# Macaron block on eight cores: the second light unit's convolution gets its SiLU in one ScalarE step, in a new hand-written order

## Chip, cores and metric

One Trainium2 chip, eight cores, one program launched on all of them. The time is device microseconds of the slowest core. Each core has five engines that run their own instruction streams and meet at semaphores: TensorE (PE; its weight loads are listed as PEld), VectorE (DVE), ScalarE (ACT), GpSimd (POOL) and SyncE (SP, which issues the DMAs).

## What is computed

Two sequences of 2048 tokens, 256 channels. A macaron block: half a feed-forward, a Mamba-2 mixer, half a feed-forward, each on a layer-normalised input and added to the stream.

```python
x = x + 0.5 * ffn(layernorm(x))          # hidden = sigmoid(x @ w1q.T) * (x @ w2q.T); hidden @ w3q.T
x = x + mixer(layernorm(x))
x = x + 0.5 * ffn(layernorm(x))

def mixer(h):
    z, xBC, dt = split(h @ W_in * mup)
    xBC = silu(conv_b + causal_conv4(xBC, conv_w))      # 768 channels: 512 of x, 128 of B, 128 of C
    dt = softplus(dt + dt_bias); dA = exp(-dt * exp(A_log))
    state = state * dA + (dt * x) B                     # per token, 64 heads
    y = state C + D * x
    g = y * silu(z); g = g * rsqrt(mean(g^2) + eps) * norm_w
    return g @ W_out
```

The weights w1, w2 and w3 are quantised to -1, 0 and 1 inside the kernel. Nothing of this is altered by the change.

## The kernel before

**Work of a core.** Four cores share a sequence. Every core computes one unit of 512 tokens of output ("own", unit 3, `OWN`) and, so that no core has to wait for another, recomputes the three units before it (units 0 to 2, "light") as far as the state that they leave: first feed-forward, layer norm, projections, convolution, decays, state. For the own unit it also does the gate z, the four output tiles of 128 tokens and the second feed-forward (passes 4 and 5, 256 tokens each).

**Order.** There is no planner in the kernel: `ORDER` (lines 87 to 161) is a list of steps for each of PE, DVE, ACT and POOL, and each engine runs its own list from front to back. A step waits on semaphores and then issues its instructions; whatever stands behind it on its engine waits with it. A step is written kind.unit.part. Those that matter here:

- `up`, `sig`, `hid`, `hhi`, `hlo`, `down`, `res` (lines 517 to 685): one slice of a feed-forward pass on PE, ACT, DVE, ACT, POOL, PE, and the residual on DVE. `hid` has two buffers, so `hid` of slice m waits for `hlo` of slice m - 2.
- `stats`, `aggr`, `var` (DVE), `pow` (POOL), `apply` (ACT): the layer norm, with F for a feed-forward and M for the mixer; then `T` or `t` (PE transposes), `xhi`, `xlo`, `xnlo` (split into two fp16 parts).
- `c.u.n` (PE line 724, then ACT line 805): the projection of channel block n of unit u, and the last tap with the bias. `conv.u.n.k` (DVE lines 988 to 1014): the other taps. `csig.u.n` (ACT line 891): see below. `silu.u.n` (POOL line 903): see below.
- `X`, `B` (PE transposes of the SiLU's results, lines 757 to 764), `w`, `xwl` (DVE), `ds` (PE line 770), `state` (DVE line 1051), `decay` (POOL): the state of a light unit. `dts.u.i` is the chain of softplus and decays in 18 small steps, `seg` its sums on PE and their Exp on ACT.
- `decays.0` to `decays.19` (PE line 1081, ACT line 1092): the own unit's decay factors, an fp16 matmul into one of two banks and an Exp out of it, so PE may be two of them ahead of ACT at most. `stack.0`, `stack.1` prepare their input.
- `z` (PE line 715, ACT line 809), and for the four tiles `xt`, `xdt`, `bg`, `g`, `btok`, `xb` (16 copies, ACT line 1237), `m`, `yst`, `yoff`, `xu`, `xw`, `sd`, `tds`, `s`, `diag`, `sum`, `y`, `gate`, `turn`, `out`, `fin`. `diag.t` needs `m.t` and `xb.t`; `yst.0` needs `state.2`, and `yst.t` needs `s` of the tile before.
- `keep.0`, `keep.1`, `keep.2` (line 576): 12, 9 and 4 matmuls of 256 columns whose result nobody reads. `bmask.0` to `bmask.3` (POOL line 1479): masks that the decays need much later. `dmat` (ACT line 1243), `w3last` (ACT line 1534): small preparations.

**The SiLU.** For a unit below `ONE_STEP` it takes two engines: ACT writes sigmoid(conv) to one of two buffers `csig`, and POOL multiplies. From `ONE_STEP` on, one ACT instruction with the function Silu does all of it in place. `silu_wait` (line 953) lets the readers wait for the engine that wrote the result. `ONE_STEP` is `PRE - 1`, so units 0 and 1 take two steps, and units 2 and 3 take one. An ACT function that isn't in the loaded table makes the compiler put an ACT_TABLE_LOAD ahead of it; Exp, Sigmoid and Silu each need a load here, and copies, squares and absolute values none.

```python
if u >= ONE_STEP:
    nc.scalar.activation(src, src, ACT.Silu).then_inc(silu_a, 1)
    return
if at >= 2:
    act.wait_ge(silu_l, at - 1)
nc.scalar.activation(csig[at % 2], src, ACT.Sigmoid).then_inc(csig_r, 1)
```

Of the kernel before, what the change touches and what calls it, by code (L numbers as in the profile page):

```python
# [199 lines left out]

ONE_STEP = PRE - 1


# [1438 lines left out]
```

## Time and profile before

| | |
|---|---|
| Time, median of 3 runs | 233.36 us (233.1 to 234.0) |
| Profiled execution, time | 233.31 us |
| Its span, slowest core (core 7) | 231.8 us; other cores 229.9 to 231.5 us |
| Granted TensorE clock, all cores | 0.996 to 1.000 |
| Busy, PE / DVE / ACT / POOL | 196.0 / 176.9 / 177.9 / 142.7 us |
| Chain that ended last | PE 60%, issue 11%, DVE 10%, POOL 6%, ACT 6%, DMA 5% |

A row of the timeline gives the start in us from the start of the span, the duration, the engine, the line of the kernel, the operation, what it writes and reads, and how many instructions are merged in it. In brackets stand the time that the engine sat idle before it, and who ended that. Instructions of an engine overlap a little, by some 0.1 us, so that rows that follow each other closely show no idle time. The table of stretches gives the busy time of each engine in each stretch, with the number of instructions. The table of waits gives total, number and longest.

### The profile page before, as it was taken

What the parts mean: (1) busy time and instruction counts of PE and PEld (TensorE: products, weight loads), DVE (VectorE), ACT (ScalarE), POOL (GpSimd) and SP (SyncE); (2) the same over time, 40 slices, a digit from 0 to 9 for tenths busy, and PEclk for the clock granted to TensorE, in tenths of its full rate; (3) what the DMA queues carried; (4) which work ended last, traced back from release to release, by engine and by line L of the source; (5) the groups of instructions that cost most, each with busy time, mean ns of one, the idle gap of its engine ahead of it and who ended that gap; (6) DMA issues with size and microseconds to landing.
All of it is one profiled execution on the core that took longest, in us unless ns stands there. A gap on an engine that the chain in (4) does not pass through costs nothing.

```text
span 231.8 us, 6105 instructions; the slowest of 8 cores (229.9 to 231.8 us)
## 1 busy us (share of the span) xinstructions
PE 196.0 (85%) x1889; PEld 124.8 (54%) x1889; DVE 176.9 (76%) x417; ACT 177.9 (77%) x356; POOL 142.7 (62%) x167
## 2 busy tenths in 40 slices
PE   0039889999999989889679778789998989799994
...
DMA packets 9456, 7.47 MB, mean 32 GB/s; under 512 B 4752, under 2 KB 8528, under 8 KB 9424
## 3 DMA queue, kind: packets, MB, share of 16 engines
...
q14 instruction: 16, 0.13, 0.2%
...
## 4 chain that ended last, share of the span: by engine, by line
PE 60%; issue 11%; DVE 10%; POOL 6%; ACT 6%; DMA 5%; SPq 0%; DVEq 0%; ACTq 0%; POOLq 0%
PE bank L537 17%; PE bank L571 9%; DMA dec<-w2T_in 5%; PE bank L724 3%; PE bank L1182 3%; PE bank L1081 3%; PE bank L701 3%; PE bank L1219 2%; PE bank L715 2%; POOL shared L675 2%; PE bank L1159 2%; DVE xc_light L1006 2%; PE bank L1149 2%; PE bank L580 2%; PE bank L1196 2%
## 5 line engine op out<-in xcount | busy, mean ns | idle before, releaser
L537 PE MATMUL bank<-shared,w12T 128*128 128x512 f16 x176 | 41.4, 379 | 1.5 <-DVE shared L660 1.4
L1006 DVE SCALAR_TENSOR_TENSOR xc_light<-bank,cw,xc_light 128x509 f32<-128x509 f32 (+2 forms) x45 | 33.5, 745 | 0.5 <-issue 0.2
L675 POOL TENSOR_TENSOR shared<-shared 128x512 f16<-128x512 f32 (+1 forms) x24 | 28.6, 1195 | 4.4 <-ACT shared L669 4.3
L724 PE MATMUL bank<-xnT,wi 128*128 128x512 f16 x126 | 29.8, 379 | 1.7 <-DVE seam L979 1.6
L537 PEld LDWEIGHTS bank<-shared,w12T 128*128 128x128 f16 x176 | 16.8, 98 | 19.3 <-issue 2.4
L571 PE MATMUL bank<-w3T,shared 128*128 128x256 f16 (+1 forms) x192 | 24.0, 272 | 0.2 <-POOL shared L675 0.2
L660 DVE SCALAR_TENSOR_TENSOR shared<-bank,shared 128x512 f32<-128x512 f32 (+1 forms) x24 | 16.4, 684 | 7.9 <-ACT shared L651 5.6
L571 PEld LDWEIGHTS bank<-w3T,shared 128*128 128x128 f16 (+1 forms) x192 | 18.4, 97 | 6.4 <-issue 1.5
L1237 ACT ACTIVATE XB<-xdt 32x128 f32<-32x128 f32 x64 | 19.6, 307 | 2.3 <-PE bank L1182 1.6
L724 PEld LDWEIGHTS bank<-xnT,wi 128*128 128x128 f16 x126 | 11.9, 98 | 14.4 <-issue 3.1
L487 POOL TENSOR_TENSOR rstdF<-vepsF,mhalf 128x4 f32<-128x4 f32 (+2 forms) x7 | 6.2, 886 | 20.3 <-DVE vepsF L478 20.3
L651 ACT ACTIVATE shared<-bank 128x512 f32<-128x512 f32 (+1 forms) x24 | 14.2, 591 | 5.7 <-PE bank L537 5.5
L669 ACT ACTIVATE shared<-shared 128x512 f16<-128x512 f32 (+1 forms) x24 | 14.6, 622 | 2.8 <-DVE shared L660 2.8
L1355 POOL TENSOR_TENSOR xu<-xdt,dec 128x512 f32<-128x512 f32 x12 | 16.7, 1420 | 0.0
L461 DVE BATCH_NORM_STATS2 statsF<-x 128x6 f32<-128x256 f32 x20 | 7.2, 411 | 10.9 <-DMA x<-x_in 10.6
L805 ACT ACTIVATE xc_light<-bank,cb,cw 128x509 f32<-128x509 f32 x15 | 11.5, 767 | 4.0 <-PE bank L724 2.9
L587 PE MATMUL bank<-wsum,ones 128*128 128x1 f32 x6 | 1.4, 302 | 14.5 <-ACT zs L1527 14.5
L907 POOL TENSOR_TENSOR xc_light<-xc_light,g 128x512 f32<-128x512 f32 x10 | 12.7, 1271 | 0.8 <-ACT g L901 0.6
L1006 DVE SCALAR_TENSOR_TENSOR xc<-bank,cw,xc 128x509 f32<-128x509 f32 (+2 forms) x18 | 12.6, 739 | 0.2
L942 POOL TENSOR_TENSOR dt_e<-dts,expA 128x256 f32<-128x256 f32 x3 | 2.2, 733 | 16.1 <-DVE dts L936 16.0
L1290 DVE TENSOR_TENSOR M<-shared,Gd 128x2048 f32<-128x2048 f32 x4 | 10.3, 2580 | 2.2 <-ACT shared L1092 1.5
L537 PE MATMUL bank<-xnT,w12T 128*128 128x256 f16 x88 | 11.3, 272 | 0.6 <-DVE xnT L636 0.5
...
## 6 DMA issues: line engine op xcount, KB each, us to landing
...
```

Of the source, the lines that this page charges most:

```text
L537: ins = nc.tensor.matmul(dst[0:n, :], w12T[:, k, col:col + n], xsplit[f][j][:, k, 0:pass_tokens(f)], start=(k == 0 and j == 0), stop=(k == ...
L571: ins = nc.tensor.matmul(dst, hsplit[f // SPLIT][j][0:n, m, at:at + P], w3T[0:n, m, :], start=(m == 0 and j == 0 and t % 2 == 0), stop=(m ...
L651: nc.scalar.activation(dst, src, ACT.Sigmoid, scale=1.0 / XS).then_inc(sig_ready, 1)
L660: nc.vector.scalar_tensor_tensor(out=dst, in0=src, scalar=HS, in1=factor, op0=ALU.mult, op1=ALU.mult).then_inc(hid_ready, 1)
L669: nc.scalar.activation(high, src, ACT.Copy).then_inc(hhi_ready, 1)
L675: nc.gpsimd.tensor_tensor(low, src, high, ALU.subtract).then_inc(hlo_ready, 1)
L724: ins = nc.tensor.matmul(dst[:], wi16[jw][:, k, col:col + P], xnT[:, jx, k, :], start=(i == 0), stop=(i == len(PRODUCTS) - 1))
L805: nc.scalar.activation(dst[:, TAPS - 1:], src[:, TAPS - 1:], ACT.Identity, scale=cw[:, n, TAPS - 1:TAPS], bias=cb[:, n:n + 1]).then_inc(ci ...
L907: nc.gpsimd.tensor_tensor(dst, dst, csig[at % 2], ALU.mult).then_inc(silu_l, 1)
L1006: ins = nc.vector.scalar_tensor_tensor(out=dst[:, shift:], in0=src[:, 0:UNIT - shift], scalar=cw[:, n, tap:tap + 1], in1=dst[:, shift:], o ...
L1237: ins = nc.scalar.activation(XB[q * BLK:(q + 1) * BLK, c, :, q * HP:(q + 1) * HP], xdt[t % 2][c * BLK:(c + 1) * BLK, q * P:(q + 1) * P].re ...
L1355: ins = nc.gpsimd.tensor_tensor(by_head(xu[:, i, :]), src, heads_bc(dec[:, U_1 + i, t, :]), ALU.mult)
```

## The change

`ONE_STEP` becomes `PRE - 2`. Unit 1's five `csig` steps are now Silu on ACT, in place, and the five POOL steps `silu.1.0` to `silu.1.4` are gone from the list. All four lists are written anew. Besides many small exchanges of neighbours:

- PE: `wsum.0 keep.0 keep.1 wsum.1 T.0.0` instead of `wsum.0 wsum.1 keep.0 T.0.0`, with `keep.2` alone behind T.0.1. `decays.16` to `decays.19`, `z.3.2` and `bg.0` now stand ahead of `ds.2.0`; `z.3.2`, `z.3.0`, `z.3.1` and `B.2.0` stand ahead of `X.2.3`.
- POOL: `bmask.0` and `bmask.1` stand behind `hlo.3.5` instead of between `hlo.3.1` and `hlo.3.5`; `pow.M.2` ahead of `hlo.3.2`.
- ACT: `dmat` moves from behind `seg.1.0` to `hhi.2.5`; `decays.16` and `decays.17` ahead of `csig.2.4`; `w3last` to the end of the list; `apply.M.2` ahead of unit 1's `csig`.
- DVE: `hid.3.5` ahead of `conv.1.0.0`; `dts.1.16` three steps of unit 1's convolution earlier; `xwl.2.2` and `xwl.2.3` right ahead of `xdt.0`; `y.2`, `gate.2` and `fin.1` with the second feed-forward's first statistics ahead of `m.3`.

```diff
     "tensor": parsed("""
-        wsum.0 wsum.1 keep.0 T.0.0 T.0.1 keep.1 keep.2 wsum.2 up.0.0 up.0.1 up.0.2 T.1.0 up.0.3 T.1.1 up.0.4
...
-        c.3.4 decays.6 decays.7 decays.8 decays.9 decays.10 decays.11 decays.12 decays.13 seg.2.0 decays.14
-        decays.15 X.2.0 z.3.0 X.2.1 X.2.2 c.3.5 ct.2.0 decays.16 X.2.3 B.2.0 z.3.1 xt.0 decays.17 ds.2.0 bg.0
-        decays.18 decays.19 skipx.0 tds.0 xt.1 yst.0 yoff.0 z.3.2 xt.2 bg.1 diag.0 yst.1 yoff.1 tds.1 turn.0
-        skipx.1 z.3.3 bg.2 diag.1 yoff.2 yst.2 out.0 skipx.2 bg.3 xt.3 diag.2 turn.1 tds.2 out.1 yst.3 skipx.3
-        turn.2 yoff.3 diag.3 T.4.0 out.2 T.4.1 turn.3 up.4.0 up.4.1 out.3 up.4.2 tt.0 up.4.3 up.4.4 down.4.0
...
+        wsum.0 keep.0 keep.1 wsum.1 T.0.0 T.0.1 keep.2 wsum.2 up.0.0 up.0.1 up.0.2 T.1.0 up.0.3 T.1.1 up.0.4
...
+        decays.6 decays.7 c.3.4 decays.8 decays.9 decays.10 decays.11 decays.12 decays.13 seg.2.0 decays.14
+        decays.15 X.2.0 decays.16 ct.2.0 decays.17 X.2.1 decays.18 c.3.5 decays.19 X.2.2 z.3.0 B.2.0 z.3.1 z.3.2
+        X.2.3 xt.0 bg.0 ds.2.0 xt.1 tds.0 yst.0 yoff.0 xt.2 skipx.0 bg.1 diag.0 yst.1 xt.3 z.3.3 tds.1 yoff.1
+        turn.0 skipx.1 bg.2 diag.1 yst.2 yoff.2 out.0 skipx.2 tds.2 turn.1 bg.3 diag.2 out.1 turn.2 yoff.3 yst.3
+        skipx.3 diag.3 T.4.0 out.2 T.4.1 turn.3 up.4.0 out.3 up.4.1 up.4.2 tt.0 up.4.3 up.4.4 down.4.0 tt.1
...
     "vector": parsed("""
...
-        res.2 stats.M.2 aggr.M.2 w.0 xwl.0.0 hid.3.3 xwl.0.1 xwl.0.2 xwl.0.3 hid.3.4 conv.1.0.0 conv.1.0.1
-        conv.1.0.2 conv.1.0.3 conv.1.1.0 var.M.2 conv.1.1.1 hid.3.5 conv.1.1.2 conv.1.1.3 conv.1.2.0 conv.1.2.1
-        conv.1.2.2 conv.1.2.3 res.3 dts.1.8 stats.M.3 aggr.M.3 dts.1.9 dts.1.10 var.M.3 dts.1.11 conv.1.3.0
-        dts.1.12 conv.1.4.0 dts.1.13 conv.1.3.1 conv.1.4.1 conv.1.3.2 conv.1.3.3 conv.1.4.2 dts.1.15 dts.1.16
-        conv.1.4.3 state.0 xnlo.3.0 xnlo.3.1 w.1 xwl.1.1 xwl.1.0 dts.3.0 dts.3.1 xwl.1.2 conv.2.0.0 xwl.1.3
...
-        xwl.2.1 xwl.2.0 ct.2.0 xwl.2.2 conv.3.5.0 xwl.2.3 conv.3.5.1 conv.3.5.2 conv.3.5.3 xdt.0 state.2 g.0 m.0
-        xdt.1 t2.0 t1.0 g.1 s.0 xdt.2 y.0 gate.0 m.1 t2.1 t1.1 g.2 ms.0 s.1 y.1 gate.1 t2.2 m.2 t1.2 g.3 xdt.3
-        fin.0 ms.1 m.3 y.2 s.2 gate.2 fin.1 stats.F.4 aggr.F.4 var.F.4 t1.3 t2.3 y.3 xlo.4.0 gate.3 ms.2 xlo.4.1
...
+        hid.3.2 res.2 stats.M.2 aggr.M.2 hid.3.3 var.M.2 w.0 xwl.0.0 xwl.0.1 xwl.0.2 hid.3.4 xwl.0.3 hid.3.5
+        conv.1.0.0 conv.1.0.1 conv.1.0.2 conv.1.0.3 conv.1.1.0 conv.1.1.1 conv.1.1.2 conv.1.1.3 conv.1.2.0
+        conv.1.2.1 conv.1.2.2 conv.1.2.3 res.3 stats.M.3 dts.1.8 aggr.M.3 dts.1.9 var.M.3 dts.1.10 dts.1.11
+        conv.1.3.0 conv.1.4.0 dts.1.12 conv.1.4.1 dts.1.13 conv.1.3.1 dts.1.15 conv.1.3.2 dts.1.16 conv.1.3.3
+        conv.1.4.2 conv.1.4.3 state.0 xnlo.3.1 xnlo.3.0 w.1 xwl.1.0 dts.3.0 xwl.1.2 dts.3.1 xwl.1.1 conv.2.0.0
...
+        conv.3.4.2 w.2 conv.3.4.3 ct.2.0 xwl.2.0 conv.3.5.0 conv.3.5.1 xwl.2.1 conv.3.5.2 conv.3.5.3 xwl.2.2
+        xwl.2.3 xdt.0 g.0 state.2 xdt.1 m.0 t2.0 t1.0 xdt.2 g.1 s.0 y.0 gate.0 m.1 t2.1 t1.1 xdt.3 s.1 g.2 ms.0
+        y.1 gate.1 t2.2 m.2 t1.2 ms.1 fin.0 s.2 g.3 y.2 gate.2 fin.1 stats.F.4 aggr.F.4 var.F.4 m.3 t1.3 t2.3
...
     "scalar": parsed("""
...
-        hhi.3.4 c.1.1 dts.1.2 dts.1.3 dts.1.4 hhi.3.5 c.1.2 csig.1.0 dts.1.5 dts.1.6 dts.1.7 csig.1.1 c.1.3
-        B.0.0 apply.M.2 c.1.4 csig.1.2 t.2.0 t.2.1 apply.M.3 csig.1.3 t.3.0 csig.1.4 t.3.1 seg.1.0 dmat dt.2.0
...
-        decays.10 decays.11 decays.12 decays.13 seg.2.0 decays.14 decays.15 csig.2.4 z.3.0 csig.3.0 csig.3.1
-        c.3.5 csig.3.2 csig.3.3 B.2.0 z.3.1 csig.3.4 csig.3.5 decays.16 decays.17 w3last decays.18 btok.0
-        decays.19 xb.0 z.3.2 btok.1 xb.1 sqr.0 btok.2 z.3.3 gt.0 xb.2 sqr.1 gt.1 btok.3 xb.3 gt.2 apply.F.4
...
+        c.1.0 hhi.3.5 c.1.1 dts.1.2 dts.1.3 dts.1.4 c.1.2 dts.1.5 apply.M.2 dts.1.6 dts.1.7 B.0.0 csig.1.0 c.1.3
+        csig.1.1 c.1.4 t.2.0 csig.1.2 apply.M.3 t.2.1 t.3.0 csig.1.3 t.3.1 csig.1.4 seg.1.0 dt.2.0 dt.3.0 c.2.0
...
+        c.3.4 decays.12 decays.13 decays.14 decays.15 seg.2.0 decays.16 decays.17 csig.2.4 c.3.5 csig.3.0
+        csig.3.1 csig.3.2 csig.3.3 z.3.0 csig.3.4 B.2.0 csig.3.5 z.3.1 decays.18 decays.19 btok.0 xb.0 z.3.2
...
+        hhi.5.3 w3last hhi.5.4 sig.5.5
     """),
     "gpsimd": parsed("""
...
-        xnlo.1.1 hlo.3.1 bmask.0 hlo.3.2 dts.1.0 hlo.3.3 dts.1.1 hlo.3.4 bmask.1 hlo.3.5 silu.0.4 silu.1.0
-        pow.M.2 silu.1.1 pow.M.3 silu.1.2 dts.1.14 xnlo.2.0 xnlo.2.1 dts.1.17 silu.1.3 bmask.2 bmask.3 dts.2.0
-        silu.1.4 dts.2.1 dts.2.14 decay.1 dts.2.17 decay.2 xw.0 xu.0 sd.0 xu.1 sum.0 xw.1 sd.1 xu.2 sum.1 xw.2
...
+        xnlo.1.1 silu.0.3 pow.M.2 hlo.3.2 hlo.3.3 dts.1.0 dts.1.1 hlo.3.4 hlo.3.5 silu.0.4 bmask.0 bmask.1
+        pow.M.3 dts.1.14 dts.1.17 xnlo.2.0 xnlo.2.1 bmask.2 dts.2.0 dts.2.1 bmask.3 dts.2.14 decay.1 dts.2.17
...
-ONE_STEP = PRE - 1
+ONE_STEP = PRE - 2
```

## Rows read from the trace of the kernel before

**Rows 1.** Page: the span, the engines' busy time, and PE's busy tenths in 40 slices.
```profile
span 231.8 us, 6105 instructions; the slowest of 8 cores (229.9 to 231.8 us)
PE 196.0 (85%) x1889; PEld 124.8 (54%) x1889; DVE 176.9 (76%) x417; ACT 177.9 (77%) x356; POOL 142.7 (62%) x167
PE   0039889999999989889679778789998989799994
```

**Rows 2.** Stretches: length, busy us of PE, PEld, DVE, ACT, POOL; clock, DMA share, GB/s.
```profile
84.00:99.00 15.00, 13.15 (x109) 7.85 (x107) 12.65 (x30) 11.56 (x19) 12.54 (x13) 1.00 0.01 2
99.00:122.00 23.00, 18.11 (x158) 11.84 (x157) 21.41 (x60) 20.46 (x35) 20.14 (x22) 1.00 0.01 2
122.00:142.00 20.00, 16.70 (x82) 8.27 (x79) 19.37 (x53) 17.26 (x39) 7.97 (x8) 1.00 0.01 1
142.00:157.00 15.00, 12.47 (x96) 7.85 (x95) 14.84 (x38) 13.49 (x24) 3.52 (x4) 1.00 0.01 2
```

**Rows 3.** Timeline of the head, ACT and PE; last, a PE row at 112 us.
```profile
15.21 2.07 ACT L500 ACTIVATE xn_ffn<-x,shiftF,rstdF 128x256 f32<-128x256 f32 x4 [0.27 <-POOL shiftF L489]
...
15.50 2.72 PE L580 MATMUL bank<-identf 128*128 128x256 f16 x12
18.01 1.75 PE L701 MATMUL bank<-identf,xn_ffn 128*128 128x128 f32 x8
19.59 1.58 PE L580 MATMUL bank<-identf 128*128 128x256 f16 x13
...
111.90 1.06 PE L701 MATMUL bank<-identf,xn_mixer 128*128 128x128 f32 x8 [1.91 <-ACT xn_mixer L500]
```

**Rows 4.** Groups of POOL instructions by line: products of the SiLU, mask selects.
```profile
L907 POOL TENSOR_TENSOR xc_light<-xc_light,g 128x512 f32<-128x512 f32 x10 | 12.7, 1271 | 0.8 <-ACT g L901 0.6 <-POOL causal L1433 0.2
L1433 POOL TENSOR_SCALAR_AFFINE_SELECT blk_mask<-blk_mask 128x1024 f16<-128x1024 f16 x8 | 10.3, 1284 | 1.1
```

**Rows 5.** Waits of DVE from 84 to 123 us.
```profile
DVE wtok L1032 <- ACT ldec L815: 1.3, 1, 1.3
...
DVE shared L660 <- POOL shared L675: 0.7, 1, 0.7
```

**Rows 6.** Timeline of ACT: the diagonals of D, and a pair of decays.
```profile
122.01 1.27 ACT L1247 ACTIVATE Dmat<-identf,dcol 128x128 f32<-128x128 f32 x4
...
150.29 1.09 ACT L1092 ACTIVATE shared<-bank 128x512 f32<-128x512 f32 x2 [0.35 <-PE bank L1081]
```

**Rows 7.** Timeline of ACT at the start of the output tiles.
```profile
164.91 1.28 ACT L1092 ACT_TABLE_LOAD   x1
166.20 1.08 ACT L1092 ACTIVATE shared<-bank 128x512 f32<-128x512 f32 x2
167.17 0.41 ACT L1536 ACTIVATE w3last<-w3T 64x256 f32<-64x256 f16 x1
...
168.88 5.08 ACT L1237 ACTIVATE XB<-xdt 32x128 f32<-32x128 f32 x16
```

**Rows 8.** Timeline of PE there: a gate projection, the last light state.
```profile
160.62 1.46 PE L715 MATMUL bank<-wi,xnT 128*128 128x512 f16 x6
...
162.79 3.60 PE L770 MATMUL bank<-M,lB 128*128 128x512 f32 x8
```

**Rows 9.** Timeline of DVE there: xdt.0, state.2, m.0.
```profile
164.08 0.68 DVE L1272 TENSOR_TENSOR xdt<-bank,dts 128x512 f32<-128x512 f32 x1
166.57 0.69 DVE L1056 TENSOR_TENSOR S<-S,bank 128x512 f32<-128x512 f32 x1 [1.81 <-PE bank L770]
...
169.25 2.29 DVE L1290 TENSOR_TENSOR M<-shared,Gd 128x2048 f32<-128x2048 f32 x1 [1.50 <-ACT shared L1092]
```

**Rows 10.** Timeline around tile 3: xu.3 on POOL, m.3 on DVE, yst.3 on PE.
```profile
195.59 5.19 POOL L1355 TENSOR_TENSOR xu<-xdt,dec 128x512 f32<-128x512 f32 x3
195.64 3.17 DVE L1290 TENSOR_TENSOR M<-shared,Gd 128x2048 f32<-128x2048 f32 x1 [0.73 <-PE bank L1182]
...
200.15 1.06 PE L1149 MATMUL bank<-S,xc 128*32 128x512 f32 x8 [1.26 <-DVE S L1324]
```

More of the change, by code:

```diff
@@ L126 @@
-        fin.0 ms.1 m.3 y.2 s.2 gate.2 fin.1 stats.F.4 aggr.F.4 var.F.4 t1.3 t2.3 y.3 xlo.4.0 gate.3 ms.2 xlo.4.1
-        fin.2 stats.F.5 aggr.F.5 var.F.5 ms.3 hid.4.0 hid.4.1 fin.3 stats.F.6 aggr.F.6 var.F.6 hid.4.2 xlo.5.0
-        hid.4.3 hid.4.4 xlo.5.1 hid.4.5 hid.5.0 hid.5.1 hid.5.2 hid.5.3 hid.5.4 hid.5.5 res.4 res.5
+        hid.0.0 hid.0.1 stats.F.2 aggr.F.2 var.F.2 hid.0.2 quant.2 hid.0.3 hid.0.4 winorm stats.F.3 aggr.F.3
+        hid.0.5 var.F.3 hid.1.0 hid.1.1 hid.1.2 res.0 stats.M.0 hid.1.3 aggr.M.0 hid.1.4 var.M.0 hid.1.5 setup
@@ new lines @@
+        conv.2.2.0 dts.3.11 conv.2.1.3 dts.3.12 conv.2.2.1 dts.3.13 conv.2.3.0 dts.3.14 conv.2.2.2 dts.3.15
+        conv.2.2.3 dts.3.16 dts.2.8 dts.3.17 conv.2.3.1 conv.2.4.0 conv.2.3.2 dts.2.9 conv.2.3.3 dts.2.10
+        stack.1 conv.2.4.1 dts.2.11 conv.3.0.0 conv.2.4.2 dts.2.12 conv.3.0.1 dts.2.13 conv.2.4.3 conv.3.1.0
+        conv.3.0.2 conv.3.1.1 dts.2.15 conv.3.2.0 conv.3.1.2 conv.3.3.0 dts.2.16 conv.3.2.1 conv.3.0.3
+        conv.3.3.1 conv.3.2.2 state.1 conv.3.2.3 conv.3.4.0 conv.3.1.3 conv.3.3.2 conv.3.4.1 conv.3.3.3
```

77 lines of the change are left out of this document (37 added, 40 removed).

## The prediction, made before the changed kernel ran

> **What bounds the kernel now.** I read the page first [rows 1]. PE is busy for 85% of the span, POOL for 62%, and the change takes work from POOL alone: a product is 1.27 us [rows 4], unit 1 has five of the ten, so 6.4 us of POOL go. On ACT a Sigmoid becomes a Silu over the same 128x512 elements, and the order of the functions Exp, Sigmoid and Silu along ACT's new list changes as often as along the old one, so no table load is added. The first question is then where POOL's time is anybody's time. PE's slices [rows 1] show the program in parts: it is full from about 30 to 84 us (feed-forward passes 0 to 2), has gaps from 84 to 152 us (convolutions and light units), and is full again at the start of the output tiles. In the part with gaps the table of stretches [rows 2] shows who is full instead: DVE with 21.4 of 23 us and 19.4 of 20 us, and 14.8 of 15 us ahead of the tiles. POOL is nearly full only from 84 to 122 us (32.7 of 38 us), and there DVE is idle for 15.00 - 12.65 = 2.35 us (84 to 99 us) and 1.6 us (99 to 122 us). So POOL's queue can cost no more than those idle times, and the rest of the effect must come from the new order. The waits of DVE [rows 5] name two of them: 0.7 us of a `hid` for POOL's `hlo`, which stood behind a mask part (two selects of 1.28 us [rows 4], and a fill), and 1.3 us of `w.1` for ACT's Exp of `seg.1.0`.
>
> **The parts of the change.** The profiled execution took 233.3 us, with a span of 231.8 us [rows 1] and 1.5 us around it, and the median of the runs shown is 233.4 us, so the sum is made against 233.3. A minus is a gain.
>
> (a) Head. Today T.0.0 starts at 18.01 us behind `keep.0`, 12 matmuls in 2.72 us, although the normalised tokens that it needs were ready at 15.21 + 2.07 = 17.28 us [rows 3]. In the new list both long keep groups run ahead of `wsum.1`, while PE would wait for the second weight matrix. T.0 then starts 0.7 us earlier at most; `xlo` also needs DVE, which quantises meanwhile, so I take -0.4, and -0.7 as the end. The other end is the clock. A keep matmul took 2.72 / 12 = 0.23 us in `keep.0` and 1.58 / 13 = 0.12 us behind T.0 [rows 3]: first the 1.2 GHz level, then the 2.4 GHz one, and the rise came by 19.59 us, 4.1 us after PE had begun to work without a break. In the new list the 21 matmuls (21 x 0.23 = 4.8 us) run early, then PE stands idle until about 17.3 us, does T.0 and four keeps, and stands again until `up.0.0`. If the level is the low one at `up.0.0`, 4.1 us of matmuls do half the work: +2.1 is the upper end. I take the gain, since PE was idle for 1.91 us ahead of the eight transposes at 111.90 us and did them in 1.06 us, against 1.75 us for the eight at 18.01 us, so an idle time of that length left the level where it was. The Trainium skill speaks against this part (TensorE: Matmul & The Clock Gate, "What's actually happening"): its default state is the throttled one and only activity releases it, so keep matmuls that end early buy less; by that rule alone the part would be +2.1 instead of -0.4, and it has a rival of its own below.
>
> (b) 30 to 84 us. PE is full [rows 1] and its work is the same; `quant.2` moves behind `hid.0.2`, and only `down.0.0` waits for it. 0; ends -0.7 and +0.7, the wait of a `hid` in rows 5 taken as the size of a new or lost wait.
>
> (c) 84 to 99 us. Without the mask parts among them `hlo.3.2` to `hlo.3.5` come as soon as ACT has rounded, and `hid.3.5` stands ahead of `conv.1.0.0` and fills what was idle time. All that can be had is DVE's 2.35 us [rows 2]. I take half, -1.2, since only 0.7 of it is put down to POOL [rows 5] and the rest to PE and ACT, whose order changes less. Ends -2.4 and 0. The mask parts cost nothing where they go: behind `hlo.3.5` POOL's next urgent step is `pow.M.3`, which waits for DVE's statistics of unit 3, behind nine convolution taps. If that cover is gone, `pow.M.3` is late by at most a part, 2 x 1.28 = 2.6 us and the fill.
>
> (d) 99 to 122 us. Removing the products takes POOL out of the path from `csig.1.3` to X.1.0 and from `csig.1.4` to B.1.0, 1.27 us each; DVE is what those transposes wait behind, so by itself 0. `dts.1.16` stands one tap earlier, which moves the Exp of `seg.1.0` forward against `w.1`. But that Exp now follows unit 1's last Silu and still has its 1.28 us table load [rows 7] between. I take -0.8 of the 1.3 us [rows 5]; ends -1.3 and 0.
>
> (e) 122 to 164 us. DVE is full [rows 2], so what (a), (c) and (d) gain moves all of it forward, if ACT and PE follow. `dmat` (1.27 us [rows 6]) leaves ACT here. Against that, a pair of decays goes round PE and ACT in 1.09 + 0.35 = 1.44 us [rows 6], and the new list has one pair more ahead of `csig.2.4`; on PE `z.3.2` (1.46 us [rows 8]) now stands ahead of X.2.3, which feeds `xwl.2.3`, behind which `xdt.0` is queued on DVE. Ends 0 and 1.46 + 1.44 = +2.9. I take +1.0: in the last 15 us PE has 15.00 - 12.47 = 2.5 us and ACT 1.5 us of idle time [rows 2], and with `dmat` gone that covers two thirds of it.
>
> (f) Start of the tiles. Today ACT does the load, `decays.16` and 17 (1.08 us), `w3last` (0.41 us) and then `decays.18`, for which it waits 0.17 us, all ahead of `xb.0`, which runs from 168.88 to 173.96 us [rows 7]; `diag.0` comes after it, and `m.0` has waited 1.50 us for the last decay [rows 9]. 1.08 + 0.41 + 0.17 = 1.66 us leave this path, and -1.7 is the end. On the other side `ds.2.0` is fed later: `xwl.2.3` is now DVE's last step ahead of `xdt.0`, so `state.2` comes about 0.2 + 3.60 us [rows 8] after `xdt.0` starts, against 166.57 - 164.08 = 2.49 us today [rows 9]: +1.3 is the end for `yst.0`. I take -1.0, because `diag.0` needs `xb.0` and `m.0`, but not `state.2`. `w3last` goes to the end of ACT's list, where ACT waits for DVE between two `hhi`; 0, and +0.4 if it doesn't fit.
>
> (g) Tiles 1 to 3. Today `m.3` (3.17 us) stands ahead of `y.2` and `s.2` on DVE, and PE waits 1.26 us for the state ahead of `yst.3` [rows 10]; DVE itself was idle for 0.73 us ahead of `m.3`. With `y.2`, `s.2` and `gate.2` first, up to 1.26 + 0.73 = 2.0 us go: the end is -2.0. What is late next is `xu.3` on POOL, which ends at 195.59 + 5.19 = 200.78 us, and `m.3` itself, which is now queued behind `fin.1` and three steps of statistics. Upper end +0.5, a third of such a queue. I take -0.8.
>
> Sum: -0.4 + 0 - 1.2 - 0.8 + 1.0 - 1.0 - 0.8 = -3.2, so 233.3 - 3.2 = **230.1 us**.
>
> **The rivals.** *The clock* (a): up.0.0 to up.0.3 start at the 1.2 GHz level. Against it stand the transposes at 112 us; for it, that the two idle times lie close together here, with little work between. 230.1 + 0.4 + 2.1 = 232.6 us.
>
> *POOL's time was hidden anyway*: DVE is full in both lists, (c) and (d) only move its idle time to another place, and the tiles run behind PE, which is full at their start [rows 1]. Then only (a) is left: 232.9 us. For it speaks that DVE's total doesn't change; against it, that rows 5 name waits whose cause goes.
>
> *PE's order ahead of X.2.3 becomes the bound* (slower). Place: `z.3.0`, `B.2.0`, `z.3.1`, `z.3.2`, X.2.3 on PE, while DVE holds `xdt.0` behind `xwl.2.3`. Price: the +2.9 of (e). The ping-pong of the decays then also swallows (c) and (d), because ACT and not DVE sets the time at 142 to 157 us, and `diag.0` gets nothing from (f): 233.3 - 0.4 + 2.9 - 0.8 = 235.0 us. It decides against the change from (e) = +2.2 on, where (a), (f) and (g) are used up. For it: PE was without idle time there already [rows 1]. Against it: the 2.5 us that PE idles before.
>
> *The change doesn't do what it says* would be a further table load, at 1.28 us [rows 7]; the lists show none, so it gets no chance of its own.
>
> **How the numbers follow.** Forecast 230.1 us: 0.61; its own spread, from half to one and a half times each term, is some 228 to 232 us. Clock, 232.6: 0.10. Hidden anyway, 232.9: 0.15. Slower, 235.0: 0.14. What a measurement of this kernel can tell from no change is about 0.5%, 1.2 us, so faster is below 232.2 us and slower above 234.5 us. Faster: 0.57 + 0.04 + 0.03 = 0.64; slower: 0.13; the same: 0.23. The range reaches from 227.8 us, where (c), (d), (f) and (g) come in nearly whole, to 234.4 us, which leaves out most of the slower rival; I leave out 0.06 below and 0.13 above.
>
> **What would show it.** (a): the first `up` starts 0.4 us earlier, with matmuls as short as before; matmuls of twice the length are the clock's rival. (c): POOL without masks between the `hlo` of pass 3, and DVE's idle time from 84 to 99 us at half of 2.35 us. (d): `w.1` waits 0.5 us instead of 1.3 us. (e): `xdt.0` starts at 164.1 - 1.4 = 162.7 us; a wait of `xwl.2.3` for X.2.3 on PE is the slower rival. (f): `xb.0` ends 2.4 us earlier, at 171.6 us. (g): PE's wait ahead of `yst.3` is gone, and `diag.3` waits for `m.3`. The prediction is wrong if DVE shows the same idle time between 84 and 122 us as before, or if `xdt.0` is not earlier than today.

## The result, and the profile after

The changed kernel takes 240.25 us (239.67 to 240.71); the kernel before took 233.55 us beside it. The ratio is 1.0285 (95% interval 1.0254 to 1.0316): slower by 6.7 us, where 230.1 us was forecast and the range ended at 234.4 us.

The page of the changed kernel (slowest core, number 5), to be read against [rows 1]:

```profile
span 238.7 us, 6090 instructions; the slowest of 8 cores (234.0 to 238.7 us)
PE 200.7 (84%) x1889; PEld 125.6 (53%) x1889; DVE 172.2 (72%) x417; ACT 178.2 (75%) x356; POOL 137.6 (58%) x162
PE   0168898999699998888977889789998999978994
PEclk9995899999799999999999999999999999999998
```

POOL lost its five products (x167 to x162, 142.7 to 137.6 us), as it should. PE has the same 1889 matmuls but is busy for 4.7 us more, and the clock row dips in slice 4 (18 to 24 us) and slice 11 (60 to 66 us). Where the time went, by start times of steps in DVE's timeline (before: core 7, after: core 5, the slowest of each):

| step | before | after | later by |
|---|---|---|---|
| quant.1 | 17.41 | 18.12 | 0.7 |
| hid.0.1 | 25.80 | 27.93 | 2.1 |
| res.1 | 62.62 | 68.61 | 6.0 |
| res.2 | 88.42 | 95.61 | 7.2 |
| res.3 | 107.50 | 115.00 | 7.5 |
| w.1 | 122.30 | 128.73 | 6.4 |
| xdt.0 | 164.08 | 171.30 | 7.2 |
| end of span | 231.8 | 238.7 | 6.9 |

So 6.0 of 6.9 us are lost before 69 us, in the part that the forecast put at -0.4 (a) and 0 (b). The table of stretches there (columns as in [rows 2]) on core 5, and under it on core 4, the fastest:

```profile
20.00:22.00 2.00, 1.06 (x6) 0.69 (x5) 1.86 (x5) 0.59 (x2) 0.00 (x0) 0.50 0.95 283
22.00:24.00 2.00, 2.00 (x6) 0.73 (x5) 1.55 (x11) 0.00 (x0) 0.09 (x1) 0.50 0.74 217
60.00:62.00 2.00, 0.22 (x2) 0.00 (x0) 1.92 (x2) 2.00 (x5) 0.00 (x0) 1.00 0.00 0
62.00:64.00 2.00, 1.82 (x13) 1.57 (x14) 0.00 (x0) 2.00 (x6) 0.34 (x1) 0.76 0.00 0
64.00:66.00 2.00, 2.00 (x8) 1.23 (x7) 0.69 (x1) 2.00 (x5) 1.93 (x2) 0.50 0.00 0
```
```profile
22.00:24.00 2.00, 2.00 (x10) 0.78 (x8) 1.50 (x9) 0.60 (x1) 1.23 (x1) 1.00 0.57 138
60.00:62.00 2.00, 2.00 (x16) 1.35 (x15) 0.00 (x0) 2.00 (x5) 1.40 (x2) 1.00 0.00 0
```

The granted clock (the number behind POOL's busy time) is 0.50, the 1.2 GHz level, in two places on core 5. Low clock came in one or both places on every core: at some point of 16 to 26 us on cores 1, 3, 4, 5 and 6, at 58 to 66 us on 0, 1, 2, 3, 5 and 7. The profiled execution of the kernel before shows 1.00 on all eight cores as far as 226 us. At the head that number has to be read beside the length of the matmuls: it also stands at 1.00 where the keeps of [rows 3] still take 0.23 us each, and it shows the low level only after a first fall. What counts there is the first `up`: the 16 matmuls of up.0.0 and up.0.1 take 3.61 us on all eight cores before. Timelines of core 5 in the second place, PE, ACT, POOL and DVE in turn, and last the POOL row of the kernel before, core 7:

```profile
62.18 0.63 PE L702 MATMUL bank<-identf,xn_mixer 128*128 128x128 f32 x4 [1.96 <-ACT xn_mixer L501]
64.83 2.69 PE L538 MATMUL bank<-shared,w12T 128*128 128x512 f16 x8
...
59.95 2.08 ACT L501 ACTIVATE xn_mixer<-x,shiftM,rstdM 128x256 f32<-128x256 f32 x4 [1.92 <-POOL shiftM L490]
...
55.89 1.02 POOL L488 TENSOR_TENSOR rstdM<-vepsM,mhalf 128x4 f32<-128x4 f32 x1
57.05 2.81 POOL L490 TENSOR_TENSOR shiftM<-nmeanM,rstdM 128x4 f32<-128x4 f32 x1
...
57.14 1.13 DVE L1598 TENSOR_SCALAR wo<-wo,nw 128x256 f32<-128x256 f32 x4
58.19 1.61 DVE L855 SCALAR_TENSOR_TENSOR wi<-xc,wi_scale,wi 128x1344 f16<-128x1344 f32 x1
...
51.88 0.20 POOL L489 TENSOR_TENSOR shiftM<-nmeanM,rstdM 128x4 f32<-128x4 f32 x1
```

Read backwards: eight `up` matmuls take 2.69 us (1.89 us where the clock is 1.00), after PE stood for 1.96 us for the transpose t.0.0, which waits for ACT's `apply.M.0`, which waits 1.92 us for POOL's `shiftM`. That is a product of 128x4 numbers. It took 2.81 us and ended at 59.86 us, just behind DVE's wilo.0 (58.19 + 1.61 = 59.80 us); in the kernel before it takes 0.20 us. Both numbers are the same on all eight cores. Two moves of the new order bring this about: DVE's `setup` (the last part of it is `wo`) now stands right ahead of wilo.0, and POOL's pow.M.0 stands behind hlo.1.3, make.3 and hlo.1.4 instead of ahead of hlo.1.3.

### The profile page after: what moved, and what is told of

Its sections match the earlier page's. It is cut to its first block, busy times and chain, and to the rows that moved or that the text cites. A ratio compares the mean times of both kernels' runs of the same rounds, so it can differ in the third digit from the quotient of the medians.

```text
span 238.7 us, 6090 instructions; the slowest of 8 cores (234.0 to 238.7 us)
## 1 busy us (share of the span) xinstructions
PE 200.7 (84%) x1889; PEld 125.6 (53%) x1889; DVE 172.2 (72%) x417; ACT 178.2 (75%) x356; POOL 137.6 (58%) x162
## 4 chain that ended last, share of the span: by engine, by line
PE 50%; issue 15%; DVE 14%; ACT 9%; POOL 6%; DMA 4%; DVEq 1%; ACTq 0%; SPq 0%; POOLq 0%
PE bank L538 13%; PE bank L572 7%; PE bank L725 4%; DMA x<-x_in 4%; PE bank L1183 3%; PE bank L1082 3%; PE bank L1220 2%; PE bank L765 2%; PE bank L716 2%; DVE xc_light L1007 2%; PE bank L702 2%; POOL rstdF L488 2%; PE bank L771 2%; ACT xn_ffn L501 1%; PE bank L1150 1%
## 5 line engine op out<-in xcount | busy, mean ns | idle before, releaser
L538 PE MATMUL bank<-shared,w12T 128*128 128x512 f16 x176 | 43.6, 397 | 1.3 <-DVE shared L637 0.9
L676 POOL TENSOR_TENSOR shared<-shared 128x512 f16<-128x512 f32 (+1 forms) x24 | 27.7, 1163 | 7.4 <-ACT shared L670 7.4
L538 PEld LDWEIGHTS bank<-shared,w12T 128*128 128x128 f16 x176 | 17.4, 102 | 21.3 <-issue 6.2
L572 PE MATMUL bank<-w3T,shared 128*128 128x256 f16 (+1 forms) x192 | 24.8, 276 | 0.6 <-POOL shared L676 0.4
L488 POOL TENSOR_TENSOR rstdF<-vepsF,mhalf 128x4 f32<-128x4 f32 (+2 forms) x7 | 9.6, 1377 | 19.7 <-DVE vepsF L479 18.8
L725 PEld LDWEIGHTS bank<-xnT,wi 128*128 128x128 f16 x126 | 11.9, 97 | 15.7 <-issue 4.0
L1356 POOL TENSOR_TENSOR xu<-xdt,dec 128x512 f32<-128x512 f32 x12 | 12.6, 1079 | 2.3 <-PE bank L1160 2.3
L771 PE MATMUL bank<-M,lB 128*128 128x512 f32 x24 | 10.9, 598 | 1.4 <-DVE seam L980 1.1
L501 ACT ACTIVATE xn_ffn<-x,shiftF,rstdF 128x256 f32<-128x256 f32 x20 | 10.6, 592 | 1.9 <-POOL shiftF L490 1.9
L661 DVE SCALAR_TENSOR_TENSOR xc_light<-bank,xc_light 128x256 f32<-128x256 f32 (+1 forms) x12 | 5.1, 423 | 9.3 <-ACT xc_light L652 6.3
## 6 DMA issues: line engine op xcount, KB each, us to landing
xu<-w3T_in SPq DMA_DIRECT2D x1, 640.0 KB, 10.6
```

The source lines that it names most:

```text
L488: nc.gpsimd.tensor_tensor(rstd[:, cols], veps[:, cols], mhalf[:, cols], ALU.pow).then_inc(ln_pow[kind], 1)
L501: ins = nc.scalar.activation(xn[:, t, :], X[:, unit, t, :], ACT.Identity, scale=rstd[:, t:t + 1], bias=shift[:, t:t + 1])
L538: ins = nc.tensor.matmul(dst[0:n, :], w12T[:, k, col:col + n], xsplit[f][j][:, k, 0:pass_tokens(f)], start=(k == 0 and j == 0), stop=(k == ...
L572: ins = nc.tensor.matmul(dst, hsplit[f // SPLIT][j][0:n, m, at:at + P], w3T[0:n, m, :], start=(m == 0 and j == 0 and t % 2 == 0), stop=(m ...
L661: nc.vector.scalar_tensor_tensor(out=dst, in0=src, scalar=HS, in1=factor, op0=ALU.mult, op1=ALU.mult).then_inc(hid_ready, 1)
L676: nc.gpsimd.tensor_tensor(low, src, high, ALU.subtract).then_inc(hlo_ready, 1)
```

## The experiments

Each is compared with the kernel before on the same chip (233.0 to 233.4 us).

**The change alone (e1).** The old lists, without `silu.1.0` to `silu.1.4` on POOL:

```diff
-ONE_STEP = PRE - 1
+ONE_STEP = PRE - 2
```

> The change without the new order: the four lists of the kernel before, only without the five products of unit 1 on POOL, and ACT's five steps of unit 1 do the whole SiLU. Theory (the new order of the first 75 us costs, the SiLU in one step costs nothing and its gain is hidden behind DVE, which is full from 99 to 164 us): 233.2 us, between 232.4 and 234.2. Rival (the SiLU step on ACT costs, by a table load or by a wait of what reads the results): 236 us or more. A gain of the size forecast (3 us) from the freed POOL alone would be 230 us.

234.02 us, ratio 1.0031 (1.0008 to 1.0054). Nothing is gained, a little is lost. From the start of w.1 to that of dts.3.17 DVE takes 16.93 us (15.42 before), and the clock is low at some point of 128 to 136 us on seven cores and at 112 to 116 us on the eighth.

**How far back the old order must reach (e2, e3, e4).** Each engine's list begins as before, up to what the kernel before had done at 62 us (e2) or 40 us (e3); in e4 only PE's first six steps are the old ones:

```diff
-PE: wsum.0 keep.0 keep.1 wsum.1 T.0.0 T.0.1
+PE: wsum.0 wsum.1 keep.0 T.0.0 T.0.1 keep.1
```

> The changed kernel, but each engine's list begins as in the kernel before, as far as that kernel had come at 62 us; behind that the new order. Theory (the whole loss is made ahead of 75 us; behind it the new order is worth about nothing, since on the core without low clock the result was 3.5 us late at res.2 and 3.5 us late at res.5): 233.0 us, between 231.5 and 234.5. Rival (the later part of the new order costs too and the low clock only goes with it): 237 us or more.

233.9 us, 1.0025 (1.0012 to 1.0038), clock 1.00 on all cores as far as 226 us.

> As the run to 62 us, but the order of the kernel before ends at 40 us, so the first up matmuls, the keeps and quant.2 stand as before, and the new order of 40 to 75 us (t.0.0 on PE ahead of up.2.2, setup, res.0 and POOL's pow.M.0) is in. Theory (two separate losses, at the first ups and near 60 us): the second stays, PE idles near 59 us and the granted clock falls to 0.5 to 0.9 at 60 to 66 us; 237 us, between 235.5 and 238.5. Rival A (the second loss is only the lateness of the first): 233 us and a clock of 1.00 at 60 us. Rival B (the first loss is made up later, only the second counts): 239.5 us.

237.15 us, 1.0158 (1.0126 to 1.0190). The clock is low at 58 to 64 us on cores 1, 2, 3 and 5, nowhere else before the end; the other four stay at 1.00 and have spans of 232.1 to 233.7 us against 235.1 to 235.7 us.

> The changed kernel with the first six steps of PE's list as in the kernel before (wsum.0 wsum.1 keep.0 T.0.0 T.0.1 keep.1), nothing else. Theory (the early keeps let the clock fall ahead of up.0.0): granted clock 1.00 at 20 to 26 us on all cores, the first up matmuls at 0.22 us instead of 0.43 us, hid.0.1 2 us earlier on the cores that were late; the loss near 60 us stays: 238 us, between 236.8 and 239.2. Rival (the place of the keeps does not set the clock, the thin work between the first ups does): the low clock at 20 to 24 us stays and the time is 240 us.

238.82 us, 1.0244 (1.0223 to 1.0265), and 1.00 at the head on all cores, with the first 16 `up` matmuls in 3.61 us. All three came out as the theory had it: the loss lies ahead of 62 us, and 240.25 - 238.82 = 1.4 us of it is the place of the keeps. That size is loose: by the ratios it is 1.0 us, and the two intervals just overlap.

**The early keeps in the kernel before (e11)**, the edit of e4 the other way round:

> The kernel before with one thing of the change: the first six steps of PE's list (wsum.0 keep.0 keep.1 wsum.1 T.0.0 T.0.1). Theory (early keeps leave PE idle ahead of up.0.0 and the clock is low there on some cores): granted clock 0.50 at 18 to 24 us on at least two of the eight cores, up matmuls of 0.43 us there, and 234.8 us, between 233.8 and 236.5, as the slowest core counts. Rival (the clock at the head depends on the later order too): 233.3 us with a clock of 1.00.

234.39 us, 1.0050 (1.0032 to 1.0068). Five of the eight cores have the low clock between 14 and 25 us. PE's timeline of core 3:

```profile
13.62 1.48 PE L580 MATMUL bank<-identf 128*128 128x256 f16 x10
14.93 0.28 PE L587 MATMUL bank<-wsum,ones 128*128 128x1 f32 x2
17.08 1.59 PE L701 MATMUL bank<-identf,xn_ffn 128*128 128x128 f32 x8 [1.87 <-ACT xn_ffn L500]
18.47 1.06 PE L580 MATMUL bank<-identf 128*128 128x256 f16 x4
19.32 0.42 PE L587 MATMUL bank<-wsum,ones 128*128 128x1 f32 x2
21.02 7.01 PE L537 MATMUL bank<-shared,w12T 128*128 128x512 f16 x24 [1.28 <-DVE shared L636]
```

The keeps are over by about 15 us, PE stands for 1.87 us and for 1.28 us, and the four keeps between (1.06 / 4 = 0.27 us each) and the first `up` run at the low level: 24 matmuls in 7.01 us. Three of the five cores lose the clock again at 110 to 118 us, so not all of the 1.1 us need belong to the head.

**One step of POOL (e13, e17).** `pow.M.0` holds `rstdM` and `shiftM`. In e13 on top of e3, in e17 on the changed kernel itself:

```diff
-POOL: hlo.1.3 make.3 hlo.1.4 pow.M.0 hlo.1.5
+POOL: hlo.1.3 pow.M.0 make.3 hlo.1.4 hlo.1.5
```

> As the run with the order of the kernel before to 40 us (237.15 us), with one step moved on POOL: pow.M.0 stands ahead of make.3 and hlo.1.4 instead of behind them, so that its second product shiftM falls beside the first part of DVE's setup and not beside the four wo products and wilo.0; setup stays where the change put it. Theory (shiftM, held off by DVE for 2.6 us, makes ACT wait for 1.9 us and PE for 1.96 us, and that idle time lets the clock fall): shiftM under 0.7 us, apply.M.0 without a wait, clock 1.00 at 56 to 66 us on all cores, 234.5 us, between 233.5 and 235.5. Rival (the idle time only moves to hid.2.1, as with the two moves of setup): 237 us or more.

234.74 us, 1.0062 (1.0037 to 1.0087), 2.4 us less than e3. POOL's timeline, core 2:

```profile
50.36 1.02 POOL L487 TENSOR_TENSOR rstdM<-vepsM,mhalf 128x4 f32<-128x4 f32 x1 [0.24 <-DVE vepsM L478]
51.53 0.20 POOL L489 TENSOR_TENSOR shiftM<-nmeanM,rstdM 128x4 f32<-128x4 f32 x1
```

> The changed kernel with one step of POOL moved: pow.M.0 ahead of make.3 and hlo.1.4. Seen so far: the same move took 2.4 us off the run with the head as before to 40 us. Theory (it acts by itself, whatever the head does): shiftM at 0.2 us, granted clock 1.00 at 58 to 68 us on all cores, the low clock at the head stays, 237.8 us, between 236.8 and 238.6. Rival (with the late head the idle time comes back near 60 us): 239.5 us or more.

237.08 us, 1.0148 (1.0109 to 1.0187): 3.2 us less than the changed kernel, with 1.00 near 60 us on all cores and the low clock of the head still there on six.

**Moving `setup` instead (e5, e6, e10).** In e5 `setup` goes behind hid.1.0 as before, in e6 with PE's first steps of e4 as well, in e10 behind wilo.1 with those steps:

```diff
-DVE: hid.1.0 hid.1.1 ... hid.1.5 setup wilo.0 hid.2.0 wilo.1 hid.2.1
+DVE: hid.1.0 setup hid.1.1 ... hid.1.5 wilo.0 hid.2.0 wilo.1 hid.2.1
```

> The changed kernel with one step of DVE's list moved: setup stands behind hid.1.0 again, as in the kernel before, instead of ahead of wilo.0. Seen so far: POOL's product shiftM (128x4) took 2.81 us instead of 0.20 us in each run with setup right beside it on DVE, and ended when wilo.0 ended; ACT's apply.M.0 waited 1.9 us for it, PE stood idle near 60 us and its clock fell. Theory (DVE's setup and wilo.0 hold POOL off, and the rest follows from that): shiftM 0.2 us, PE's idle time near 60 us under 1 us, granted clock 1.00 at 60 to 66 us, 237.0 us, between 236 and 238. Rival (t.0.0 stands too early on PE, whatever POOL does): idle time and low clock stay, 239.5 us or more.

241.37 us, 1.0370 (1.0337 to 1.0404).

> The changed kernel with two things as before: setup behind hid.1.0 on DVE and the first six steps of PE's list. Theory (the two losses are separate and add up; what is left is quant.2 behind hid.0.2 and the later order): 240.2 - 1.4 - 3.2 = 235.6 us, between 234.6 and 236.6. Rival (the head's loss comes back in another place once PE is in time at 60 us): 237 us, as with setup alone.

239.61 us, 1.0288 (1.0244 to 1.0332).

> The changed kernel with the first six steps of PE's list as before, and DVE's setup behind wilo.1, ahead of hid.2.1, where DVE was idle for 3.2 us and POOL mostly too. Seen so far: behind hid.1.0 setup took 6.1 us beside POOL's hlo.1.0, xlo.2.0 and clear, and PE stood for 2.96 us near 46 us instead of near 60 us. Theory (setup must lie beside an idle POOL; then neither engine holds the other off): setup 2.6 us, shiftM under 0.7 us, no low clock near 60 us, and from 238.8 us, the run with the keeps alone, 2 us of clock and about 1 us of order go: 235.7 us, between 234.5 and 236.7. Rival (t.0.0 on PE ahead of up.2.2 sets the idle time): 238.5 us.

240.29 us, 1.0309 (1.0278 to 1.0340). All three forecasts failed, and the rows say why. The wait for `shiftM` is gone, but now DVE is the one that is held. e6, core 1, DVE, then POOL, then PE:

```profile
42.07 5.15 DVE L1593 TENSOR_SCALAR cw<-cw,mupc,wi_scale 128x4 f32<-128x4 f32 x6 [0.61 <-POOL wi_scale L847]
45.95 1.28 DVE L1595 COPY seam<-cb 128x15 f32<-128x15 f32 x1
...
46.19 1.99 DVE L1598 TENSOR_SCALAR wo<-wo,nw 128x256 f32<-128x256 f32 x4
...
41.93 2.26 POOL L676 TENSOR_TENSOR shared<-shared 64x512 f16<-64x512 f32 x2
44.26 1.17 POOL L629 TENSOR_TENSOR shared<-xdt,shared 128x512 f16<-128x512 f32 x1
45.37 1.80 POOL L1491 MEMSET XB<- 128x2048 f32 x1
...
48.92 1.46 PE L538 MATMUL bank<-shared,w12T 128*128 128x512 f16 x6 [2.96 <-DVE shared L661]
```

`setup` takes 46.19 + 1.99 - 42.07 = 6.1 us beside a POOL that works without a break, against 2.5 us in the changed kernel (55.76 to 58.27 us on core 5), where POOL is the one held. At the same place of DVE's list it took 3.3 us in the kernel before, whose POOL did other steps then. In e10 it takes 6.4 us. PE's idle time (2.96 us) and, on most cores, a low clock move to 46 to 56 us, or to 62 to 72 us in e10.

**`quant.2` (e14)** in the kernel before:

```diff
-DVE: hid.0.1 quant.2 stats.F.2 hid.0.2 hid.0.3
+DVE: hid.0.1 stats.F.2 hid.0.2 quant.2 hid.0.3
```

> The kernel before with one step moved on DVE: quant.2 (2.0 to 2.9 us) behind hid.0.2, as in the change, instead of ahead of stats.F.2. The forecast put this at nothing, since only down.0.0 waits for quant.2. Theory (it stands ahead of hid.0.3 on a DVE that is behind there, and that is the 1.7 us between the run to 40 us and the run with the keeps alone): hid.0.5 about 1 to 2 us later and 234.8 us, between 233.8 and 235.8. Rival (PE has slack there, the forecast was right): 233.3 us.

234.10 us, 1.0036 (1.0019 to 1.0054): half of the 1.5 us expected, but not nothing. Counted from hid.0.0, hid.0.5 starts 0.7 to 0.8 us later. PE's timelines of core 0 and core 1 of this one execution, later on:

```profile
110.72 1.06 PE L701 MATMUL bank<-identf,xn_mixer 128*128 128x128 f32 x8 [1.91 <-ACT xn_mixer L500]
111.69 3.67 PE L770 MATMUL bank<-M,lB 128*128 128x512 f32 x8
```
```profile
112.02 1.06 PE L701 MATMUL bank<-identf,xn_mixer 128*128 128x128 f32 x8 [1.91 <-ACT xn_mixer L500]
112.99 5.37 PE L770 MATMUL bank<-M,lB 128*128 128x512 f32 x8
```

The same idle time, the same transposes, and then the clock falls on one core and not on the other. It falls here on three of the eight cores, and near 112 us also on one core of e16, whose lists are the old ones there but for unit 1's products and a mask. A difference of under 1 us between two runs can therefore hold some of this.

**What the change alone costs (e7, e9).** e7 adds 16 keep matmuls on PE to e1, e9 moves a mask on POOL:

```diff
 e7:
-PE: c.2.3 B.1.0
+PE: c.2.3 keep.3 B.1.0
 e9:
-POOL: bmask.2 bmask.3 dts.2.0 dts.2.1
+POOL: bmask.2 dts.2.0 dts.2.1 bmask.3
```

> The change alone in the order before, as in the first run, and one more step on PE: 16 keep matmuls (128x256, 0.12 us each) between c.2.3 and B.1.0, where PE stood idle for 2.98 us in the first run (1.48 us in the kernel before) and the granted clock fell to 0.50 at 132 to 134 us. Theory (without POOL's products PE comes earlier to B.1.0, waits longer for DVE's taps there, loses its clock and that costs 1.3 us between w.1 and dts.3.17): granted clock 1.00 at 130 to 136 us and 232.7 us, between 232.0 and 233.4. Rival (the 1.3 us come from the SiLU on ACT, the clock is a side effect): 234 us as without the filler.

235.86 us, 1.0120 (1.0092 to 1.0148). The theory fell. The clock at 130 to 136 us is 1.00 on all cores, and yet w.1 to dts.3.17 takes 16.93 us as in e1, on core 2, whose clock was never low. (Other cores lost theirs at 110 to 116 us or 140 to 145 us.) Its DVE, then its POOL:

```profile
123.25 1.00 DVE L918 TENSOR_TENSOR dt_q<-dtr,mup_dt 128x256 f32<-128x256 f32 x1
124.35 1.31 DVE L924 TENSOR_TENSOR dt_q<-dt_q,bias_dt 128x256 f32<-128x256 f32 x1
...
122.70 2.69 POOL L1433 TENSOR_SCALAR_AFFINE_SELECT blk_mask<-blk_mask 128x1024 f16<-128x1024 f16 x2
```

and the same in the kernel before, core 2:

```profile
122.68 0.41 DVE L918 TENSOR_TENSOR dt_q<-dtr,mup_dt 128x256 f32<-128x256 f32 x1
123.20 0.42 DVE L924 TENSOR_TENSOR dt_q<-dt_q,bias_dt 128x256 f32<-128x256 f32 x1
...
122.47 0.96 POOL L1483 MEMSET blk_mask<- 128x1024 f16 x1
```

Without silu.1.3 POOL reaches bmask.3 earlier, so DVE's two steps meet its selects instead of its fill, and take 1.00 + 1.31 us instead of 0.83 us: 1.5 us.

> The change alone in the order before, as in the first run, with one step moved on POOL: the mask part bmask.3 (a fill and two selects) stands behind dts.2.0 and dts.2.1 instead of ahead of them. Seen so far: without silu.1.3 the selects of bmask.3 came earlier and ran beside DVE's dts.3.0 and dts.3.1, which took 1.00 and 1.31 us instead of 0.41 us each, also on a core whose clock stayed at 1.00; the filler on PE did not bring this back. Theory (DVE steps with two inputs in SBUF and POOL's selects hold each other off): dts.3.0 and dts.3.1 at 0.4 to 0.7 us, dts.3.17 where it was in the kernel before, 233.0 us, between 232.2 and 233.6. Rival (the SiLU step on ACT or the clock costs it): 234 us as in the first run.

233.45 us, 1.0004 (0.9978 to 1.0030); w.1 to dts.3.17 takes 15.80 us. So the SiLU in one step, with the collision taken out, is worth nothing either way.

**Looking for what the new order gains (e8, e12, e15, e16).** e8: old order to 86 us, then the new one, with `m.3` on DVE ahead of `fin.1` instead of behind var.F.4. e12: e9 with DVE's steps from res.3 to state.0 in the new order. e15: e1 with DVE, ACT and POOL in the new order from 108 to 139 us. e16: e9 with the new order from 170 us on.

> The lists begin as in the kernel before as far as that had come at 86 us, behind that the new order without the products, with one step moved: m.3 on DVE ahead of fin.1 and the statistics of pass 4 instead of behind them. Seen so far in the run to 62 us: 0.8 us lost between 62 and 88 us against the kernel before, diag.3 on PE waited 1.0 us for m.3, and POOL's pow of pass 4 took 2.62 us beside m.3 instead of 0.70 us. Theory (both go, the rest of the new order is worth what it was): 233.9 - 0.8 - 1.0 = 232.1 us, between 231.2 and 233.0. Rival (the tail is set elsewhere, by POOL's gates and PE): 233.3 us.

235.45 us, 1.0103 (1.0078 to 1.0128): PE's idle time ahead of t.1.0 is 2.05 us, and the clock falls on cores 0 and 2 at 84 us (spans of 233.1 and 233.6 us, against 230.6 to 231.8 us on the others).

> As the run with bmask.3 moved, and DVE's steps from res.3 to state.0 in the new order (dts.1.15 and dts.1.16 one tap earlier), which is the one place where the new order gained: w.1 came 1.0 us earlier against res.3. Theory (this gain is kept when the steps behind it do not collide with POOL): 232.3 us, between 231.4 and 233.0. Rival (PE then comes early to B.1.0 or c.3.0, stands idle for longer and the clock falls on some core): 234 us or more.

235.25 us, 1.0072 (1.0045 to 1.0098).

> The change alone in the order before, with the new order of DVE, ACT and POOL only for the steps that the kernel before does between 108 and 139 us (PE's list as before). There the new order brought w.1 forward by 1.0 us. Theory (a gain there is kept as far as no DVE step comes beside a POOL select and PE's clock holds): 232.6 us, between 231.6 and 233.4. Rival (PE reaches c.3.0 with a longer idle time, and the clock falls on some cores): 234 us or more.

235.38 us, 1.0092 (1.0069 to 1.0116). In e12 and e15 res.3 to w.1 takes 15.7 and 15.9 us, against 14.79 us before and 13.7 us in the whole new order: the gain belongs to lists that fit each other, not to a part of them. Clock falls at 110 to 122 us or later on six (e12) and five (e15) cores.

> The order before with bmask.3 behind dts.2.1 (233.45 us), and the new order only from 170 us on, the output tiles and the last passes. Seen so far: from m.0 to res.5 the new order took 0.75 us less than the one before in the run to 62 us. Theory (the tiles gain when they start on time): 232.6 us, between 231.8 and 233.2. Rival (what the tiles gain, POOL's pow of pass 4 beside m.3 takes back, 2.62 us instead of 0.70 us): 233.5 us.

234.96 us, 1.0067 (1.0044 to 1.0089). From m.0 to y.3 core 1 takes 36.45 us (36.6 to 37.1 on the cores before), from y.3 to hid.4.0 6.89 us (6.06 before). So the tiles gain at most 0.7 us and what follows loses 0.8 us, which is the way of the rival; but the time lies 1.5 us above the rival's too. The clock may be a part of that: in the profile the slowest core, core 4, lost it at 112 and at 140 us, before the new order begins.

**The three steps together (e18):** the changed kernel with the edit of e4, with `quant.2` ahead of stats.F.2, and with the edit of e17.

> The changed kernel with three steps moved back in its first 60 us: the first six of PE's list as before, quant.2 ahead of stats.F.2 on DVE, pow.M.0 ahead of make.3 and hlo.1.4 on POOL. All else as in the change. Theory (the loss is made of these three and a rest of about 1 us in the later order): 240.2 - 1.4 - 0.8 - 2.4 = 235.6 us, between 234.5 and 236.6. Rival (the loss lies in the order as a whole, and the clock falls in a new place): 238 us or more.

235.61 us, 1.0080 (1.0050 to 1.0110), clock 1.00 on all cores as far as 226 us. No version is faster than the kernel before.

## Why the prediction was wrong, point by point

**(b), 30 to 84 us, "PE is full and its work is the same; 0"** is the step that failed most: at res.2, just behind its end, the changed kernel is 7.2 us late. A full slice says that PE was fed in the old order, not that it would be in a new one. The steps that feed it had been moved, and I looked only at `quant.2`. What counts most is that `setup` on DVE and pow.M.0 on POOL now meet: 3.2 us go when pow.M.0 alone moves out of the way (e17). Moving `setup` instead gains nothing, as it then meets other steps of POOL (e5, e6, e10). `quant.2` costs 0.8 us (e14), not 0.

**(a) Head.** Forecast -0.4; the clock's rival, with a chance of 0.10, came instead: 1.4 us (e4), and 1.1 us by itself (e11), a little over half of its +2.1. My ground against it, that 1.91 us of idle time at 112 us had left the clock where it was, was no safe ground: e14 shows the clock falling after exactly that idle time on one core and holding on another. The rule that was weighed there (Trainium skill, TensorE: Matmul & The Clock Gate, "What's actually happening": throttled is the default, activity releases it) named the right direction.

Sum of these: 1.4 + 0.8 + 3.2 = 5.4 us by single moves, and 240.25 - 235.61 = 4.6 us taken together; they overlap. By the ratios the loss splits as the old order reaches further back: 1.0 us for the place of the keeps (e4), 2.0 us for the rest up to 40 us (e3), 3.1 us from 40 to 62 us (e2) and 0.6 us behind. Of the 2.2 us that e18 still lacks to the kernel before, 0.6 us is the later order (e2); the rest lies in the order ahead of 62 us and was not taken apart further.

**(c) to (g)** were to give 2.8 us together. From res.2 to the end of the span the slowest core gained 7.2 - 6.9 = 0.3 us (first table).

**(c) to (e).** The stretches that answer to the first two lines of [rows 2], on core 5, 8 us later:

```profile
92.00:107.00 15.00, 13.43 (x108) 8.14 (x109) 12.31 (x32) 12.29 (x21) 11.50 (x13) 1.00 0.01 2
107.00:130.00 23.00, 19.25 (x170) 13.10 (x169) 21.48 (x59) 20.54 (x36) 17.10 (x17) 1.00 0.01 2
```

(c) failed: DVE idles for 2.69 us where it should have been half of 2.35 us. The wait for POOL [rows 5] went, but DVE now waits 0.84 and 0.46 us for PE's X.0 and, behind hid.3.5, 1.06 us for ACT's c.1.0; res.2 to res.3 takes 19.4 us, 19.1 before. (d) came: w.1 waits 0.74 us instead of 1.3 us [rows 5], and comes 1.1 us earlier against res.3 (table above). The ground given, `dts.1.16` one tap earlier, is not shown: it moved two taps (past conv.1.3.3 and conv.1.4.2), and in e12, with these DVE steps alone in the new order, w.1 came later against res.3. (e) came in size: xdt.0 loses 7.2 - 6.4 = 0.8 us against w.1, forecast +1.0; the wait of `xwl.2.3` for X.2.3, the slower rival, is only 0.66 us, and what the rest of the 0.8 us is was not tested, so the size may be luck. But the forecast start of 162.7 us was out of reach by then.

**(f) and (g)** were right about what goes and wrong about what is next. Core 5, DVE, then ACT, PE and POOL:

```profile
171.30 0.68 DVE L1273 TENSOR_TENSOR xdt<-bank,dts 128x512 f32<-128x512 f32 x1
175.82 0.69 DVE L1057 TENSOR_TENSOR S<-S,bank 128x512 f32<-128x512 f32 x1 [3.44 <-PE bank L771]
177.02 2.28 DVE L1291 TENSOR_TENSOR M<-shared,Gd 128x2048 f32<-128x2048 f32 x1
...
173.23 5.10 ACT L1238 ACTIVATE XB<-xdt 32x128 f32<-32x128 f32 x16
...
206.55 1.04 PE L1150 MATMUL bank<-S,xc 128*32 128x512 f32 x8
209.60 2.06 PE L1183 MATMUL bank<-XB,M 128*32 128x32 f32 x128 [0.92 <-DVE M L1291]
...
207.29 2.62 POOL L488 TENSOR_TENSOR rstdF<-vepsF,mhalf 128x2 f32<-128x2 f32 x1 [2.35 <-DVE vepsF L479]
```

`xb.0` ends 178.33 - 171.30 = 7.0 us after xdt.0 starts, against 173.96 - 164.08 = 9.9 us before [rows 7, 9]: 2.9 us gained on ACT. Little of it arrives, because state.2 waits 3.44 us for ds.2.0 and m.0 is queued behind it on DVE: m.0 starts 5.7 us after xdt.0, 5.2 us before [rows 9]. `diag.0` starts 9.6 us after xdt.0, 10.6 us before, and y.0 13.1 us, 13.7 us before. "`diag.0` needs `xb.0` and `m.0`, but not `state.2`" forgot that queue. In (g) the wait ahead of `yst.3` is gone and diag.3 waits 0.92 us for m.3, as foreseen; not foreseen is that pow.F.4 now runs beside m.3 and takes 2.62 us, against 0.70 us before. As far as y.3 (f) and (g) gain 1.2 us on this core, of the 1.8 us forecast; from y.3 to hid.4.0, 7.1 us against 6.1 us, 1.0 us of it is lost again, and 0.3 us is left at the end. pow.F.4 is not all of that loss: in e8, with m.3 ahead, it takes 0.70 us again and the stretch still 6.6 us.

**POOL's time hidden anyway**, a rival with 0.15, was right for the change by itself: 1.0004 in e9.
